# Fused attention sums and a folded router in a one-layer language model with mixture of experts

## What was changed

- The values of each head are stored in a block of 32 columns of which 16 hold ones. One product per head gives weighted values and row sums together; the separate products with `head_ones` go. The result is turned back to rows by four transposes (two turned the sums before), divided by row on VectorE, and the quotient is turned by two transposes and copied by ScalarE. The turn of the widened reciprocals goes.
- The router, centred over its inputs, is multiplied into `wo` and into `proj` once at the start. Eight more columns of the `wo` product and a small product of the embedding give the logits before the second norm; `x2` is no longer turned, nor multiplied by the router. `x2` itself is made later in the step.
- In the last chunk of the inner width, which has 64 rows, the low part of the activations lies in the other 64 rows, with the weights repeated there: `narrow` has 17 products, not 18.
- A piece of an expert's weights is scaled and rounded one tile earlier than its low part is made on GpSimd, and the order of tile indices moves from GpSimd to VectorE.

```diff
+WIDE = D + EXPERTS
...
         def split_in(s):
 
-            return (0, 1) if s == 0 else (s + 1,) if s < PIECES - 1 else ()
+            return (1, 2) if s == 0 else (s + 2,) if s < PIECES - 2 else ()
...
+                if front is not None:
+
+                    waits_apart(eng, (hashed, 5), (f_r1, front.i + 1), (attnT_sb, front.i + 1), (base_sb, front.i))
+                    eng.tensor_scalar(new_base[:, D:], attn_t[:, D:], aF[:, 0:1], None, ALU.mult).then_inc(lg_base, 1)
...
 
                 wait(eng, xeT_ps, at.i - 1)
                 wait(eng, w_slot, at.i - 1)
-                eng.tensor_copy(tok_idx[:, at.u:at.u + 1], tok_of[:, bass.ds(at.i, 1)]).then_inc(tidx, 1)
...
                 if prep is not None:
-                    for n in split_in(s):
+                    for n in split_in(s - 1) if s > 0 else (0,):
                         second_weights(*prep, n)
                 if prev is not None:
                     scatter(prev)
...
+            eng.wait_ge(r_mean, 1)
+            for c in range(KC):
+                mm = eng.matmul(PT[0][:, 0:EXPERTS], mean_of, rw_s[:, c, 0:EXPERTS], start=(c == 0), stop=(c == KC - 1))
+            mm.then_inc(r_mean_ps, 1)
+            for m in range(KC):
+                for c in range(KC):
+                    mm = eng.transpose(S[0][:, (m * KC + c) * P:(m * KC + c + 1) * P], wo_s[:, c, m * P:(m + 1) * P], ident[:, :])
+            mm.then_inc(r_turned, 1)
+            for m in range(KC):
+                mm = eng.transpose(S[1][:, m * P:(m + 1) * P], proj_s[:, m * P:(m + 1) * P], ident[:, :])
+            mm.then_inc(r_turned, 1)
             eng.wait_ge(fold_sb, 3)
+            eng.wait_ge(r_flat, 2)
+            eng.wait_ge(r_centred, 1)
+            for n in range(KC + 1):
+                for m in range(KC):
+                    turned_w = wo_t[:, m, n * P:(n + 1) * P] if n < KC else proj_t[:, m, :]
+                    mm = eng.matmul(PT[1][:, n * EXPERTS:(n + 1) * EXPERTS], turned_w, centred_r[:, m, :], start=(m == 0),
+                                    stop=(m == KC - 1))
+            mm.then_inc(r_fold, 1)
+            eng.wait_ge(r_put, 2)
...
-                    wait(eng, av_sb, at.i)
-                for col in (0, D):
-                    for b in range(2):
-                        for j in range(QUARTERS):
-                            h = 8 * two + 2 * j + b
-                            turned = probs_t[:, h // QH, (h % QH) * P:(h % QH + 1) * P]
-                            if col == 0:
-                                mm = eng.matmul(AV[j * ROWS:(j + 1) * ROWS, two * P:(two + 1) * P],
-                                                v_half[:, at.u, h * ROWS:(h + 1) * ROWS], turned, start=(b == 0),
-                                                stop=(b == 1), skip_group_check=True)
-                            else:
-                                mm = eng.matmul(AV[j * ROWS:(j + 1) * ROWS, D + two * P:D + (two + 1) * P],
-                                                head_ones[:, b * ROWS:(b + 1) * ROWS], turned, start=(b == 0),
-                                                stop=(b == 1), skip_group_check=True)
+                    wait(eng, attn_sb, at.i)
+                for h in range(8 * two, 8 * two + 8):
+                    g, j = h // QUARTERS, h % QUARTERS
+                    mm = eng.matmul(AV[j * ROWS:(j + 1) * ROWS, g * P:(g + 1) * P], v_one[:, at.u, h * ROWS:(h + 1) * ROWS],
+                                    probs_t[:, h // QH, (h % QH) * P:(h % QH + 1) * P], start=True, stop=True,
+                                    skip_group_check=True)
...
                 if chosen is not None:
-                    eng.wait_ge(attn_sb, chosen.i + 1)
-                    wait(eng, c_idx, chosen.i)
+                    eng.wait_ge(attnT_sb, chosen.i + 4)
+                    wait(eng, hid_sb, chosen.i)
                     for c in range(KC):
-                        mm = eng.matmul(OB[:, D:2 * D], attn_t[:, c, :], wo_s[:, c, :], start=(c == 0), stop=(c == KC - 1))
+                        mm = eng.matmul(OB[:, 0:WIDE], attn_t[:, c * P:(c + 1) * P], wo_s[:, c, :], start=(c == 0), stop=(c == KC - 1))
...
-                    wait(eng, hid_sb, back.i)
-                    turn(OB, av_row[:, D:2 * D], sumT_ps)
+                    for g in range(QUARTERS):
+                        mm = eng.transpose(AV[:, g * P:(g + 1) * P], av_row[:, g * P:(g + 1) * P], ident[:, :])
+                    mm.then_inc(row_ps, 1)
                 if mid is not None:
...
-                    eng.wait_ge(wide_sb, back.i + 1)
-                    turn(OB, wide_rec, norm_ps)
...
-                    eng.wait_ge(x2_sb, chosen.i + 1)
-                    if mid is not None:
-                        eng.wait_ge(pT_sb, 4 * mid.i + 2)
-                    turn(PT[1], x2[:, chosen.u, :], x2T_ps)
+                if mid is not None:
+                    eng.wait_ge(pT_sb, 4 * mid.i + 2)
+                if early is not None:
+                    eng.wait_ge(embT_sb, early.i + 1)
+                    wait(eng, attnT_sb, early.i)
+                    eng.matmul(PT[1][:, D:WIDE], emb_t[:, :], proj_r[:, :], start=True, stop=True).then_inc(lg_ps, 1)
+                if back is not None:
+                    eng.wait_ge(attn_sb, back.i + 1)
+                    eng.wait_ge(attnT_sb, copies(early, back) - 1)
+                    turn(PT[1], attn, attnT_ps)
                 if mid is not None:
                     weigh_values(mid, 0)
                 if front is not None:
...
-                if chosen is not None:
-                    eng.wait_ge(x2T_sb, chosen.i + 1)
-                    if back is not None:
-                        eng.wait_ge(attn_sb, back.i + 1)
-                    for c in range(KC):
-                        mm = eng.matmul(OB[:, D:D + RN], x2_t[:, c, :], rw_s[:, c, :], start=(c == 0), stop=(c == KC - 1))
-                    mm.then_inc(lg_ps, 1)
                 if mid is not None:
-                    wait(eng, x2T_sb, mid.i - 1)
+                    eng.wait_ge(attnT_sb, copies(early, back))
                     probs_turn(mid, 3)
...
-                        for h_part, w_part in ((h_hi, 0), (h_hi, 1), (h_lo, 0)):
+                        both = half == 1 and c == 2
+                        for h_part, w_part in ((h_hi, 0), (h_hi, 1)) if both else ((h_hi, 0), (h_hi, 1), (h_lo, 0)):
                             mm = eng.matmul(bank[6][:, 0:D], h_part[:, half, c * P:(c + 1) * P],
                                             parts[c][w_part],
                                             start=(half == 0 and c == 0 and h_part is h_hi and w_part == 0),
-                                            stop=(half == 1 and c == 2 and h_part is h_lo))
+                                            stop=(both and w_part == 1))
                 mm.then_inc(y_ps, 1)
...
+            eng.wait_ge(r_turned, 2)
+            eng.copy(wo_t.rearrange("p a b -> p (a b)"), S[0][:, :]).then_inc(r_flat, 1)
+            eng.copy(proj_t.rearrange("p a b -> p (a b)"), S[1][:, 0:D]).then_inc(r_flat, 1)
...
-                eng.copy(hi, whole).then_inc(w_hi, 1)
+                if n == PIECES - 1:
+                    eng.copy(hi, whole).then_inc(down_hi, 1)
+                    eng.wait_ge(down_hi, r + 1)
+                    eng.copy(whole[0:P - LAST, 2 * D:], hi[0:P - LAST, 2 * D:]).then_inc(w_hi, 1)
+                else:
+                    eng.copy(hi, whole).then_inc(w_hi, 1)
...
-                    eng.copy(v_half[:, mid.u, :].rearrange("p (g x e) -> p g x e", x=4, e=HD)[:, :, 0:4:3, :],
-                             VB[:, 0:D].rearrange("p (g b e) -> p g b e", b=2, e=HD)).then_inc(v_sb, 1)
+                    eng.copy(v_one[:, mid.u, :].rearrange("p (h x) -> p h x", x=ROWS)[:, :, 0:HD],
+                             VB[:, 0:D].rearrange("p (h e) -> p h e", e=HD)).then_inc(v_sb, 1)
...
-                if chosen is not None:
-                    eng.wait_ge(o_nm, chosen.i + 1)
-                    wait(eng, x2T_ps, chosen.i - 1)
-                    wait(eng, x_lo, chosen.i - 1)
-                    eng.activation(x2[:, chosen.u, :], hidden[:, chosen.u, :], ACT.Identity, bias=nmO[:, 0:1],
-                                   scale=rO[:, 0:1]).then_inc(x2_sb, 1)
                 if mid is not None:
                     exps(mid, 2)
-                if chosen is not None:
-                    eng.wait_ge(x2T_ps, chosen.i + 1)
-                    wait(eng, lg_ps, chosen.i)
-                    eng.copy(x2_t.rearrange("p a b -> p (a b)"), PT[1][:, 0:D]).then_inc(x2T_sb, 1)
+                if back is not None:
+                    eng.wait_ge(attnT_ps, back.i + 1)
+                    wait(eng, o_ps, back.i)
+                if early is not None:
+                    eng.wait_ge(lg_ps, early.i + 1)
+                    wait(eng, lg_base, early.i)
+                if early is not None or back is not None:
```

(128 more changed lines are left out.)

52 lines of the change are left out of this document (19 added, 33 removed).

## The program it belongs to

```python
h = tok(x)                                  # 0.5 * (weight[h1] @ proj + weight[h2] @ proj)
y = layernorm(layernorm(h), ln_w, ln_b)
weights = softmax(q @ k.T / 4 + causal)     # per head
attn = einsum('bhst,bhte->bshe', weights, v).reshape(..., 256)
h = h + attn @ wo + layernorm(h)
x2 = layernorm(h)
probs = softmax(x2 @ router_w.T); top_w, top_idx = top_k(probs, 2)
h = h + sum over the two experts of top_w * (silu(x2 @ gate.T) * (x2 @ up.T)) @ down.T
```

## Where the time went without the edit

| | before |
|---|---|
| time, median of 3 | 939.91 us |
| profiled execution | 937.21 us, span 935.4 us |
| PE busy | 833.9 us (89%) |
| PEld busy | 703.5 us (75%) |
| DVE busy | 644.8 us (69%) |
| ACT busy | 525.6 us (56%) |
| POOL busy | 497.3 us (53%) |
| 100 to 200 us (attention): PE, DVE, ACT, POOL busy | 99.48, 77.70, 65.00, 49.43 us |
| 470 to 600 us (experts, weights being split): PE, DVE, ACT, POOL busy | 119.19, 98.99, 84.60, 84.74 us |
| 800 to 920 us (experts, no splitting): PE, DVE, ACT, POOL busy | 120.00, 66.69, 58.82, 65.09 us |

### Its profile

The page is one execution under the profiler, slowest core; times in us unless marked ns, Lnnn a source line. Parts: engine busy times, 40 slices in busy tenths (PEclk is TensorE's granted clock), DMA queues, the critical chain, the costliest instruction groups (busy, mean ns, idle before and its releaser), DMA issues. The chain is left out here.

```text
span 935.4 us, 31931 instructions
## 1 busy us (share of the span) xinstructions
PE 833.9 (89%) x10430; PEld 703.5 (75%) x10431; DVE 644.8 (69%) x1765; ACT 525.6 (56%) x1244; POOL 497.3 (53%) x711
## 2 busy tenths in 40 slices
PE   3899999999999999952489898898999899999995
PEld 1677777777777777631379798798988899999995
DVE  2477777777777788849777687777776455555553
ACT  1466666666666666542176566656666544555442
POOL 3344444444444443236456667666676755555553
PEclk9799999999999999955599999999999999999998
DMA  6328860010001110000002222222222332223222
GB/s 178 89 58 225 221 180 28 28 28 28 28 28 28 28 30 27 24 24 6 18 18 48 36 35 45 34 44 35 45 34 35 47 47 46 45 39 50 45 42 28
DMA packets 48807, 49.19 MB, mean 53 GB/s; under 512 B 14736, under 2 KB 43152, under 8 KB 48752
## 3 DMA queue, kind: packets, MB, share of 16 engines
q0 software_dynamic: 15680, 20.80, 14.3%
q1 hardware_dynamic: 33072, 27.69, 10.2%
HBM read 30.60 MB, written 17.86 MB: 52 GB/s over the span
## 5 line engine op out<-in xcount | busy, mean ns | idle before, releaser
L848 PE MATMUL bank<-region,gu_all 128*128 128x128 f16 x4686 | 280.1, 220 | 3.9 <-DVE region L1405 3.1
L848 PEld LDWEIGHTS bank<-region,gu_all 128*128 x4686 | 273.9, 98 | 6.5 <-issue 4.8
L610 POOL DMA_INDIRECT out_hidden<-region,row_idx x71 | 121.3, 1709 | 74.3 <-DVE region L1426 37.5
L870 PE MATMUL bank<-down_all,region 128*128 x1278 | 153.9, 276 | 3.3 <-DVE region L1413 1.9
L1405 DVE SCALAR_TENSOR_TENSOR region<-bank,tile_gain,region 128x384 f32<-128x384 f32 x142 | 86.3, 615 | 81.7 <-ACT region L1058 50.4
L870 PEld LDWEIGHTS bank<-down_all,region 128*128 128x128 f16 x1278 | 122.6, 99 | 21.8 <-issue 6.3
L1055 ACT ACTIVATE region<-bank,tile_gain 128x384 f32<-128x384 f32 (+1 forms) x142 | 74.9, 527 | 106.6 <-PE bank L848 105.1
L599 POOL DMA_INDIRECT region<-normed_tokens,tok_idx x71 | 75.0, 1056 | 60.1 <-POOL tok_idx L597 53.1
L918 ACT ACTIVATE region<-bank,region 128x128 f32<-128x128 f32 x256 | 73.2, 369 | 58.2 <-DVE region L1130 58.2
L1070 ACT CAST region<-region 128x384 f16<-128x384 f32 x142 | 65.7, 509 | 68.4 <-PE bank L870 62.9
L954 ACT ACTIVATE region<-bank 128x512 f32<-128x512 f32 x128 | 72.4, 597 | 55.1 <-PE bank L678 55.1
(11 more groups left out here) (211 smaller groups left out, 1433.1 us busy)
## 6 DMA issues: line engine op xcount, KB each, us to landing
gu_all<-in_gate_up SPq DMA_DIRECT2D x16, 352.0 KB, 4.1
normed_tokens<-x_row SPq DMA_DIRECT2D x32, 129.0 KB, 2.4
gu_all<-in_gate_up SPq DMA_DIRECT2D x16, 256.0 KB, 4.2
down_all<-in_down SPq DMA_DIRECT2D x8, 512.0 KB, 5.2
out_hidden<-hidden SPq DMA_DIRECT2D x32, 128.0 KB, 1.7
region<-normed_tokens,tok_idx POOLq DMA_INDIRECT x71, 2.9
out_hidden<-region,row_idx POOLq DMA_INDIRECT x71
region<-in_emb,gathered_idx POOLq DMA_INDIRECT x64, 2.8
```

Source lines behind the costliest of these rows:

```text
L610: eng.indirect_dma_start(out=out, out_offset=bass.IndirectOffsetOnAxis(ap=row_idx[:, at.u:at.u + 1], axis=0), in_=y_s[:, at.u, :], in_offs ...
L848: mm = eng.matmul(out, parts[c][w_part], xe_t[:, at.u, (x_part * KC + c) * P:(x_part * KC + c + 1) * P], start=(c == 0 and x_part + w_part ...
L870: mm = eng.matmul(bank[6][:, 0:D], h_part[:, half, c * P:(c + 1) * P], parts[c][w_part], start=(half == 0 and c == 0 and h_part is h_hi an ...
```

## Forecast, written ahead of the run

The prediction took TensorE to bound the attention steps and expert tiles. It summed 940 - 24 (attention) + 4 (start) - 8 (one product fewer) - 18 (waits for gathered rows) = 894 us, range 876 to 915.

## Timing with the edit

New time over old: 0.9475, so faster.

The kernel after took 890.64 and 890.17 us, beside a median of 939.66 us of four runs of the kernel before (939.04 to 940.53): a ratio of 0.9475, 95% interval 0.9457 to 0.9493, so about 49 us less. Two further executions of the new kernel took 1,994.04 and 2,541.78 us; nothing measured here explains them (the granted clock was 1.0 in both), and they are left out of every comparison.

A forecast was written before the change was run, and what follows sets the result against it.

The forecast's parts named there:

- -24 us for attention: Attention steps, bound by TensorE: 0.85 to 0.9 us less a step over 32 steps, 27 us, less 3 for the last steps.
- +4 at the start: Ahead of the first attention step: the new products are serial and add 4 us by estimate.
- -8 for one product fewer: Expert tiles, bound by TensorE: one of 18 products goes, 0.12 us a tile over 71 tiles, -8 us.
- -18 for waits: TensorE's waits for gathered rows: about 18 of 21.1 us go, with pieces ready a tile ahead and index copy off GpSimd.
- one of the two runs of products with the ones: Attention step, after the first half of the scores: TensorE waits for ScalarE's exponentials, so one saving of 0.62 us is lost.
- the router product: Attention step: its removal takes 0.58 us of TensorE's work away.
- Four transposes instead of two: Attention step: the two added transposes cost TensorE 0.38 us at most.
- The turn of the normed rows: Attention step: its removal saves about 0.38 us, taken from the like pair of transposes.
- the small product: Attention step: the added small product of the embedding costs TensorE 0.2 us by estimate.
- The forecast's rival: Attention held by its VectorE and ScalarE chain: each step grows 0.9 us, about 947 us in all; chance of slower 0.07.

## Looking back

### Why the time came out near the forecast, and which steps missed

**The main cause.** Of the 49 us some 42 come from how the experts' weights and rows are prepared, and they come through GpSimd. With the old order of the pieces and the copy of the token index both put back, and all else of the change kept, the kernel took 932.15 us against 890.4. The old order alone costs 24 us (914.6), the copy alone 17 (907.17), and they add. That 42 is more than the marks between the kernels before and after show for these tiles (31.9 us), because under the new kernel the old preparation ran even slower than before: tiles 0 to 42 took 291.9 us with it, 284.55 in the kernel before and 252.68 in the kernel after. Most of those 7 us stand in longer waits of TensorE for gathered rows (28.6 us against 21.1 in the kernel before); why these are longer was not found. In the tiles that prepare weights GpSimd has gathers, adds to the output, low parts and small copies in one fixed order. With a piece scaled only a few operations ahead, it waited 39.5 us for ScalarE and its gathers came late; with the copy it lost about half a microsecond for the copy and 0.8 until the gather that reads it began, in each tile. TensorE then stood waiting, with the old order mostly for rows (14.8 us of waits from 470 to 750 us), with the copy mostly for VectorE (15.6 us).

**The sum hides two misses.** The forecast was -24 us for attention, +4 at the start, -8 for one product fewer and -18 for waits, in all 894 us. The marks in the two timelines of the kernels before and after give -11.3 us up to the first expert tile (forecast: -20), -9.0 for the product fewer (3.5 us in the 26 tiles after the preparation, and the same 0.13 us taken for each of the 42 tiles before them, where it can't be measured by itself), and -26.4 for the rest of the preparing tiles (forecast: -18). The gain up to the first tile was put too high by about 9 us, that of the preparation too low by about 8; that the two nearly cancel is luck. The -11.3 are 6.7 lost at the start, 14.3 won from the first to the last of the 32 copies of weighted values, and 3.7 won between there and the first tile.

**Attention: the mechanism held, the size did not.** It was said that TensorE bounds the step and that one of the two runs of products with the ones is lost to a wait for the exponentials. Both are so: with the products of the first half of the heads issued twice the kernel took 902.73 us, 12.3 more, with those of the second half twice 889.09, none more, and a new wait of 0.47 us stands before the next transposes. But the step shortened by 0.575 us in the mean, not by 0.85 to 0.9 (the terms themselves gave 1.6 - 0.62, about 1.0; no reason was given for counting less). The step that failed is adding the lengths of records as if they were TensorE's time. Records overlap: from the start of the second half's values to the start of what follows the ones it took 309.00 - 307.99 = 1.01 us before and 291.92 - 291.35 = 0.57 after, so a run of ones of 0.62 us was worth 0.44. In the same way the router product was worth 1.29 - 0.88 = 0.41, where its record of 0.58 was counted. Four transposes instead of two cost 0.43 - 0.21 = 0.22, where 0.38 was counted. The turn of the normed rows, counted as 0.38 saved against 0.2 for the small product, gave nothing: with the small product in its place, and the turn of the quotient in the place of the turn of the reciprocals, TensorE took 2.55 us from the scores to the values before and after. So -0.44 - 0.41 + 0.22 = -0.63 us. The 0.44 of the second half goes to the wait: from the start of the `wo` product to that of the transposes behind it TensorE took 310.19 - 309.00 = 1.19 us before and 293.55 - 291.92 = 1.63 after, and about 0.1 more in every other step, which leaves about the 0.575 that were measured. The Trainium skill, page Perfetto Trace Analysis, section "Tensor Engine Instruction (MATMUL, LD_WEIGHTS)", says that the profiler works out TensorE's end times instead of observing them. The trace agrees in so far as records overlap: the values that start at 307.99 end by their record at 308.64, and the products with ones behind them start at 308.45.

**The start: +6.7 us, not +4.** The serial products ahead of the first step put its first transpose off from 19.00 to 21.36 us. The other 4.3 us go with the clock: TensorE, busy 19.22 of 23.9 us, was granted half rate for 23.9 us, where it had been 13.7 (busy 10.21). This is not a fixed price: in seven further runs with the same opening the stretch lasted from 17.1 to 27.3 us, and the first copy of weighted values moved with it: it started at 46.9 to 47.8 us where the stretch lasted 17.1, at 49.2 and 49.3 where it lasted 20.5, at 50.9 in the kernel after (23.9) and at 53.3 at 27.3. With the shortest stretch the start would have cost 2.7 to 3.6 us, so 3 to 4 of the 6.7 us vary between runs and are no price of the change.

**One product of 18.** Tiles without preparation went from 5.93 to 5.795 us, 0.13 each, where 2.13 / 18 = 0.12 was forecast. TensorE bounds these tiles, and there the record was a fair measure. In the tiles that prepare weights the product fewer gave nothing that shows as long as GpSimd was late: with the old preparation they got no faster (291.9 us against 284.55).

**The waits for rows.** The kernel before had 21.1 us of waits for gathered rows, of which 18 were forecast to go. All went, and that they came from low parts held behind ScalarE was right: with the old order put back 14.8 us of them return. The copy of the index had its share only beside the old order: with the copy alone put back 2.6 us return, with both 28.6; by itself it costs its 17 us beside waits of TensorE that are mostly for VectorE (15.6 us), which was not forecast. The half rate was not foreseen: where TensorE had stood still for 2.7 and 2.1 us in the kernel before (at 523 and 646 us), the clock was then granted at half for 3.4 us, half of which, as an estimate, is lost each time. Neither stretch is left after. 21.1 + 2 x 1.7 = 24.5 of the 26.4 us that the marks show; the last 2 are not placed. Not every idle gap did this: four others of 1.8 to 2.0 us in these tiles of the kernel before were not followed by it, nor was one of 2.9 us at 461 us in the kernel after. A third such stretch, ahead of the first `narrow`, also went (about 1.6 of the 11.3 us up to there), but not for good: in the run with the second half's products doubled it is there.

**What stays open.** Beside those 7 us: how the 17 us of the index copy come about. With the copy on GpSimd, VectorE's small product `gain_parts` is held behind GpSimd's low parts, 1,014 ns in the mean where it takes 509 in the kernel after and 178 in the kernel before, and ScalarE waits 16.9 us for what follows it, where it waits 1.2 in the kernel after. That this hold carries the 17 us fits, but is not shown: with one input of that product moved to PSUM the product was free (173 ns), yet VectorE's next operation with two inputs in SBUF was held in its place (1,425 ns instead of 549) and the kernel took 914.63 us. With another small copy taken from GpSimd 10 of the 17 us came back (897.42 us), but the hold was shorter there as well (716 ns), so GpSimd's own time and the hold were not separated.

The forecast's rival, that the chain through VectorE and ScalarE holds the attention step so that the time would rise to 947 us, fell: steps became shorter, and the wait on that chain is about half a microsecond a step.

### What to carry to other kernels

Cost TensorE's work from the start of one group to the start of the next, not from the lengths of records, and look for the wait that takes over when a piece is removed: of two equal savings in a step one was lost whole. Ask of an engine that looks half busy (GpSimd at 53% of the span in the kernel before) whether it is full in the stretch where others depend on it; there a copy of one number a row cost 17 us in all. An idle gap of TensorE can cost more than its length, as the clock may be granted at half after it (here for 3.4 us after gaps of 2.1 to 3.1 us, though not after every one).

### What the runs showed of the hardware

- VectorE's product of 24 numbers a row with both inputs in SBUF took 178 ns in the mean in the kernel before, 509 ns in the kernel after, 1,014 ns with the token index copied on GpSimd again, where GpSimd's low parts often run beside it, and 173 ns there with one input in PSUM. The Trainium skill, page SBUF — State Buffer, section "Who interferes with whom", says that a VectorE instruction with two SBUF inputs contends with a GpSimd instruction that reads SBUF, for a pair of ports that is an exclusive lock. These runs agree, and they show where it leads: with the one product freed, VectorE's next operation with two SBUF inputs took 1,425 ns instead of 549, and the kernel was 7 us slower.
- A copy of one index a row and the indirect transfer that reads it cost GpSimd 0.5 us (the mean with the copy put back alone; 0.3 to 0.8 us in the other runs that have it) and then about 0.8 us of waiting (29.3 us in 37 waits).
- TensorE's stretch at half rate at the start varied from 17.1 to 27.3 us between kernels with the same opening, and the first copy of weighted values moved from 46.9 to 53.3 us with it.
